# Chunks of h: the first load in unit 30, places in RW and RX, and another order of a pair

### What does this kernel compute?

```python
def reference(L0_attn_x, L0_attn_Wq, L0_attn_Wk, L0_attn_Wv, L0_attn_Wo, L0_ffn_ln_gamma, L0_ffn_ln_beta, L0_ffn_fc1_q, L0_ffn_fc1_scales, L0_ffn_fc1_bias, L0_ffn_fc2_q, L0_ffn_fc2_scales, L0_ffn_fc2_bias):
    ...
            def step(carry, inp):
                kv, z = carry
                qt, kt, vt = inp
                kv = kv + jnp.einsum('bhd,bhe->bhde', kt, vt)
                z = z + kt
                num = jnp.einsum('bhd,bhde->bhe', qt, kv)
                den = jnp.einsum('bhd,bhd->bh', qt, z) + EPS
                return ((kv, z), num / den[..., None])
    ...
            out = jnp.einsum('btd,ed->bte', out, Wo)
    ...
        h = (x - mu) * jax.lax.rsqrt(var + EPS) * ln_gamma + ln_beta
        hf = h.reshape(-1, H)
        w1 = _dequant(fc1_q, fc1_scales, G)
        y = hf @ w1 + fc1_bias
        y = jax.nn.silu(y)
        w2 = _dequant(fc2_q, fc2_scales, G)
        z = y @ w2 + fc2_bias
        return residual + 0.5 * z.reshape(residual.shape)

    x = L0_attn_x
    xn = _layernorm(x, axis=-1)
    s = _L0_attn_ref(xn, L0_attn_Wq, L0_attn_Wk, L0_attn_Wv, L0_attn_Wo)
    g = _silu(_L0_ffn_ref(xn, L0_ffn_ln_gamma, L0_ffn_ln_beta, L0_ffn_fc1_q, L0_ffn_fc1_scales, L0_ffn_fc1_bias, L0_ffn_fc2_q, L0_ffn_fc2_scales, L0_ffn_fc2_bias))
    x = x + s * g
    return x
```

### Which lines change?

The load of chunk 0 and two of the three loads of statistics are issued by SyncE in unit 30, after other waits than before. The chunks' places are no longer two in RW in turn: chunks 4, 6 and 7 go to RX, over blocks 0 and 1 of o after 8 and 16 projection tiles, and the others stay in RW. Each load waits for its own place, and the first block of W1 is loaded after chunk 3, before chunks 6 and 7, the second after chunk 5. VectorE runs the first part of chunk 0 in unit 31, and makes the differences of both chunks of a pair ahead of the low halves of either. ScalarE's positions for the chunks are changed. The loads of the last step share semaphores in fours instead of twos. The functions `load_stats`, `keep_2x`, `keep_h` and `load_w1` are moved up unchanged, as is the rest of `load_h`.

```diff
--- before.py
+++ after.py
@@ -52,7 +52,7 @@
 PD2_O = [12288, 14336]
 RW_N = 19722
 
-XD_O = [0, 4096]
+XD = [(0, 4096), (0, 0), (0, 4096), (0, 0), (1, 0), (0, 4096), (1, 4096), (1, 0)]
 XR_O = 16384
 SE_O = 14336
 
@@ -277,8 +277,8 @@
     return sum(on_dve(i) for i in range(e + 1))
 
 
-AT_A = [3, 4, 9, 11, 17, 19, 24, 26]
-AT_T = [5, 6, 12, 14, 20, 22, 27, 28]
+AT_A = [3, 4, 10, 12, 16, 18, 22, 24]
+AT_T = [5, 6, 13, 14, 19, 20, 25, 26]
 
 
 def build_nc():
@@ -420,7 +420,8 @@
             return po(k, 1, 0, 3584).rearrange("r (m s w) -> r m s w", m=7, s=2)[:, :, lo, :]
 
         def hx(n, o, w):
-            return rw(XD_O[n % 2] + o, w)
+            r, a = XD[n]
+            return rx(a + o, w) if r else rw(a + o, w)
 
         def h_op(n):
 
@@ -529,7 +530,7 @@
-        hxl = [sem("hxl%d" % i) for i in range(2)]
+        hxl = [sem("hxl%d" % i) for i in range(4)]
...
@@ -614,6 +615,54 @@
+            def load_h(n):
+
+                H, k = 1 - n // 4, n % 4
+                if n == 0:
+                    sync.wait_ge(vd, 64)
+                    sync.wait_ge(wlo, NCH)
+                elif n == 1:
+                    sync.wait_ge(qd, NU)
+                    sync.wait_ge(kd, NU)
+                elif n == 4:
+                    sync.wait_ge(wod, 8)
+                elif n == 6:
+                    sync.wait_ge(wod, 16)
+                else:
+                    sync.wait_ge(hlo, {2: 1, 3: 2, 5: 3, 7: 5}[n])
...
@@ -646,6 +695,12 @@
                                    in_=HB[:, 2 * OS_O + 1024 * (u % 2):
                                           2 * OS_O + 1024 * (u % 2) + 1024]
                                    ).then_inc(ost[u % 2], 16)
+                if u == 30:
+                    sync.wait_ge(plo[1], NPA)
+                    sync.wait_ge(st2, 16)
+                    load_stats(1, 0)
+                    load_stats(1, 1)
+                    load_h(0)
                 if p == 7:
 
                     sync.wait_ge(kd, 28 + b + 1)
@@ -657,78 +712,38 @@
                     ).then_inc(orl[b], 16)
 
 
...
-            def load_h(n):
-
-                H, k = 1 - n // 4, n % 4
-                if n == 0:
-                    sync.wait_ge(qd, NU)
-                    sync.wait_ge(kd, NU)
-                elif n == 1:
-                    sync.wait_ge(vd, 64)
-                    sync.wait_ge(wlo, NCH)
-                else:
-                    sync.wait_ge(hlo, n - 1)
...
-            sync.wait_ge(plo[1], NPA)
-            sync.wait_ge(st2, 16)
-            load_stats(1, 0)
-            load_stats(1, 1)
-            load_h(0)
             load_h(1)
             sync.wait_ge(dd, NU)
             load_stats(1, 2)
-            for n in range(8):
-                if n % 2 == 0:
-                    keep_2x(n)
-                    keep_2x(n + 1)
-                if n == 2:
-
-                    sync.wait_ge(hsb, 4)
-                    sync.wait_ge(hmu, 4)
-                    for j in range(3):
-                        load_stats(0, j)
-                sync.wait_ge(hlo, n + 1)
-                if n + 2 < 8:
-                    load_h(n + 2)
-                if n < 4:
-                    keep_h(n)
-                if n >= 6:
-                    for j in range(2):
-                        sync.wait_ge(h2s[j], 16 * 4)
-                        sync.wait_ge(pst[0][j], 16 * (NPA // 2))
-                    load_w1(n - 6)
+            keep_2x(0)
+            keep_2x(1)
+            load_h(2)
+            keep_h(0)
+            load_h(3)
+            keep_h(1)
+            keep_2x(2)
+            load_h(4)
+            keep_2x(3)
+            sync.wait_ge(hmu, 4)
+            for j in range(3):
+                load_stats(0, j)
+            load_h(5)
+            keep_h(2)
+            keep_h(3)
+            for j in range(2):
+                sync.wait_ge(pst[0][j], 16 * (NPA // 2))
+            load_w1(0)
+            keep_2x(4)
+            keep_2x(5)
+            load_h(6)
+            load_h(7)
+            sync.wait_ge(hlo, 6)
+            load_w1(1)
+            keep_2x(6)
+            keep_2x(7)
+            sync.wait_ge(hlo, 8)
+            for j in range(2):
+                sync.wait_ge(h2s[j], 16 * 4)
 
...
@@ -1168,7 +1183,7 @@
 
             def h_first(n):
 
-                vector.wait_ge(hxl[n % 2], 32 * (n // 2 + 1))
+                vector.wait_ge(hxl[n % 4], 32 * (n // 4 + 1))
                 vector.wait_ge(hrl, 32 * (n // 4 + 1))
                 for j in range(2):
                     t = h_rows(n)[j]
@@ -1269,6 +1284,8 @@
                 if nu < NU:
                     max_k(nu)
                 o_lo(u)
+                if u == 31:
+                    h_first(0)
                 if prep_of(u) is not None:
                     p_dequant(prep_of(u), 1)
                 if u == 0:
@@ -1283,17 +1300,17 @@
                     vector.tensor_copy(RW[0:48, RS_O:RS_O + P], bank(6, 0, P)[0:48, :]
                                        ).then_inc(rcp, 1)
             for n in range(0, 8, 2):
-                h_first(n)
                 if n == 0:
                     h_first(n + 1)
                     h_mult(n)
                 else:
+                    h_first(n)
                     h_mult(n)
                     h_first(n + 1)
                 h_mult(n + 1)
                 h_split(n)
+                h_split(n + 1)
                 h_lows(n)
-                h_split(n + 1)
                 h_lows(n + 1)
             vector.tensor_scalar_mul(b2h[:], b2s[:], 0.5).then_inc(b2d, 1)
 
```

More of the change, by code:

```diff
@@ L568, in build_nc @@
         fps = sem("fps")
-        fxl = [sem("fxl%d" % i) for i in range(8)]
+        fxl = [sem("fxl%d" % i) for i in range(4)]
         gsi = sem("gsi")
@@ L616, in keep_prep, with load_stats, keep_2x, keep_h @@
                                    ).then_inc(pst[kind][k % 2], 16)
+            def load_stats(H, j):
+                sync.dma_start(
+                    out=rw(XR_O + 1024 * j, 1024),
+                    in_=st_sc[j:j + 1, 1024 * H:1024 * H + 1024]
+                    .partition_broadcast(P)).then_inc(hr2 if j == 2 else hrl, 16)
+            def load_h(n):
[12 more added lines that the diff above has]
+                    sync.wait_ge(hlo, {2: 1, 3: 2, 5: 3, 7: 5}[n])
+                src = xt.rearrange("(j k r) t -> k r j t", j=2, k=4)[k]
+                t = 1024 * H
+                sync.dma_start(out=hx(n, 512, 1024).rearrange("r (j t) -> r j t", j=2),
+                               in_=src[:, :, t:t + 512]).then_inc(hxl[n % 4], 16)
+                sync.dma_start(
+                    out=hx(n, 0, 3072).rearrange("r (j w) -> r j w", j=2)[:, :, 0:512],
+                    in_=src[:, :, t + 512:t + 1024]).then_inc(hxl[n % 4], 16)
+            def keep_2x(n):
+                H, k = 1 - n // 4, n % 4
+                sync.wait_ge(h2x, n + 1)
+                sync.dma_start(out=r_sc[H, k], in_=hx(n, 2048, 2048)
+                                ).then_inc(h2s[n % 2], 16)
+            def keep_h(n):
+                sync.wait_ge(hlo, n + 1)
+                sync.dma_start(out=h_sc[n], in_=HB[:, 7168 * n:7168 * n + 7168]
+                               ).then_inc(hos[n], 16)
+            def load_w1(g):
+                o = 2 * W1_O[g % 2]
+                i = 2 * (g % NSUB)
+                sync.dma_start(out=WB[:, o:o + 7168].rearrange("r (c w) -> r c w", c=2),
+                               in_=w1_sc[i:i + 2].rearrange("c r w -> r c w")
+                               ).then_inc(w1l[g % 2], 16)
             load_x_rows(0)
@@ L794, in load_last @@
                                in_=xt[n * P:n * P + P, 1024 + TB * blk:1024 + TB * blk + TB]
-                               ).then_inc(fxl[e // 2], 16)
-                sync.dma_start(out=fx(e, 512), in_=s_sc[n, 2 + blk]).then_inc(fxl[e // 2], 16)
+                               ).then_inc(fxl[e // 4], 16)
+                sync.dma_start(out=fx(e, 512), in_=s_sc[n, 2 + blk]).then_inc(fxl[e // 4], 16)
             for j in range(2):
@@ L989, in _ @@
                     gpsimd.wait_ge(gsi, e + 1)
-                    gpsimd.wait_ge(fxl[e // 2], 64)
+                    gpsimd.wait_ge(fxl[e // 4], 128)
                     gpsimd.tensor_tensor(z, z, fx(e, 512), ALU.mult)
@@ L1409, in g_mul @@
                 vector.wait_ge(gsi, e + 1)
-                vector.wait_ge(fxl[e // 2], 64)
+                vector.wait_ge(fxl[e // 4], 128)
                 vector.tensor_tensor(z, z, fx(e, 512), ALU.mult).then_inc(gmu, 1)
```

### What does the profiler show before the change?

The page is one execution under the profiler, slowest core; times in us unless marked ns, Lnnn a source line. Parts: engine busy times, 40 slices in busy tenths (PEclk is TensorE's granted clock), DMA queues, the critical chain, the costliest instruction groups (busy, mean ns, idle before and its releaser), DMA issues.

```text
span 2087.8 us, 36111 instructions; the slowest of 8 cores (2074.8 to 2087.8 us)
## 1 busy us (share of the span) xinstructions
PE 2024.1 (97%) x11141; PEld 1087.1 (52%) x11141; DVE 1332.4 (64%) x2231; ACT 639.0 (31%) x954; POOL 943.5 (45%) x780
## 2 busy tenths in 40 slices
PE   5999999999999999989999999999999999999996
PEld 4766676676776644434444444444444444444443
DVE  6645445445444365847777777777577776767767
ACT  4434334334343233422222222221322122121213
POOL 1038768768678100023544545442534434332346
PEclk9999999999999999999999999999999999999998
DMA  5339989879886769584545444444965545432326
GB/s 175 97 103 226 237 196 247 206 213 227 220 225 195 209 187 266 183 272 125 179 142 179 133 164 154 143 158 120 284 207 151 178 128 185 146 126 82 119 74 196
DMA packets 168264, 368.28 MB, mean 176 GB/s; under 512 B 13920, under 2 KB 92560, under 8 KB 166544
## 3 DMA queue, kind: packets, MB, share of 16 engines
q1 hardware_dynamic: 154832, 334.53, 55.4%
q10 hardware_dynamic: 13248, 31.46, 4.9%
HBM read 263.16 MB, written 102.79 MB: 175 GB/s over the span
## 4 chain that ended last, share of the span: by engine, by line
PE 84%; DMA 6%; DVE 3%; ACT 2%; issue 2%; POOL 1%; DVEq 1%; POOLq 1%; ACTq 0%; SPq 0%
PE PS L1775 21%; PE PS L1776 21%; PE PS L1777 21%; PE PS L1781 14%; DMA RW<-xt 3%; PE PS L1891 2%; PE PS L1846 2%; DMA r_sc<-RW 1%; PE PS L1868 1%; PE PS L1887 1%; DMA RW<-wk 1%; PE PS L1854 1%; PE PS L1956 1%; ACT RH L1590 1%; DMA RW<-w_sc 1%
## 5 line engine op out<-in xcount | busy, mean ns | idle before, releaser
L1309 DVE TENSOR_TENSOR RX<-PS,RX 128x512 f32<-128x512 f32 x912 | 586.5, 685 | 195.7 <-PE PS L1777 191.7
L928 POOL TENSOR_TENSOR RW<-RW 128x512 bf16<-128x512 f32 x221 | 254.9, 1160 | 756.9 <-ACT RW L1706 753.9
L1781 PE MATMUL PS<-RX,RW 128*128 128x512 bf16 x1536 | 347.2, 379 | 2.7 <-ACT RH L1551 2.7
L1775 PE MATMUL PS<-RH,RW 128*128 128x512 bf16 x896 | 340.3, 380 | 9.5 <-DMA RW<-w_sc 9.5
L1776 PE MATMUL PS<-RH,RW 128*128 128x512 bf16 x896 | 340.3, 380 | 0.0
L1777 PE MATMUL PS<-RH,RW 128*128 128x512 bf16 x896 | 340.1, 380 | 0.0
L1775 PE MATMUL PS<-RW,RX 128*128 128x512 bf16 x732 | 277.3, 379 | 1.4 <-POOL RW L928 0.7
L1777 PE MATMUL PS<-RW,RX 128*128 128x512 bf16 x732 | 277.4, 379 | 0.0
L1776 PE MATMUL PS<-RW,RX 128*128 128x512 bf16 x732 | 277.4, 379 | 0.0
L1781 PEld LDWEIGHTS PS<-RX,RW 128*128 128x128 bf16 x1536 | 151.6, 99 | 166.3 <-issue 3.6
L1689 ACT ACTIVATE RW<-RW,b1s 128x512 f32<-128x512 f32 x128 | 92.3, 721 | 472.7 <-DVE RW L1389 469.4
(11 more groups left out here) (132 smaller groups left out, 2788.4 us busy)
## 6 DMA issues: line engine op xcount, KB each, us to landing
RW<-w_sc SPq DMA_DIRECT2D x32, 1792.0 KB, 10.4
RX<-w_sc SPq DMA_DIRECT2D x173, 256.0 KB, 4.3
w_sc<-RH SPq DMA_DIRECT2D x28, 896.0 KB, 5.0
w_sc<-RW SPq DMA_DIRECT2D x24, 896.0 KB, 6.5
RW<-fq SPq DMA_DIRECT2D x39, 512.0 KB, 11.4
RW<-fs SPq DMA_DIRECT2D x39, 512.0 KB, 13.4
RH<-fq SPq DMA_DIRECT2D x25, 512.0 KB, 6.8
RH<-fs SPq DMA_DIRECT2D x25, 512.0 KB, 8.2
```

The lines of the kernel that those rows point to most:

```text
L928: gpsimd.tensor_tensor(y_at(g, j, 1), yt(q[o]), y_at(g, j, 0), ALU.subtract).then_inc(yop, 1)
L1309: vector.tensor_tensor(z, src, z, ALU.add).then_inc(zev, 1)
L1775: tensor.matmul(out, lh, rh_, start=start, stop=False)
L1781: return tensor.matmul(out, ll if i == 2 else lh, rl if i == 1 else rh_, start=start and i == 0, stop=stop and i == 2)
```

### How long did it take before?

| | |
|---|---|
| median of 3 timed runs | 2089.39 us |
| lowest and highest of them | 2088.63 and 2412.57 us |
| the profiled execution's own time | 2089.51 us |
| its span, core 5, the slowest | 2087.8 us |
| spans of the other cores | 2074.8 to 2083.7 us |
| TensorE busy | 2024.1 us, 97% |
| VectorE busy | 1332.4 us, 64% |
| ScalarE busy | 639.0 us, 31% |
| GpSimd busy | 943.5 us, 45% |
| mean DMA rate | 176 GB/s |
| chain that ended last | PE 84%, DMA 6%, DVE 3% |

### What was expected?

TensorE, 97% busy, was taken to bound the kernel, so only its idle time and clock could be won. Terms of -8.5, -1.7 and -1.3 us gave -11.5 us together, hence 2078 us, range 2073 to 2085 us.

### What happened to the run time?

The kernel needs nearly the same time, 0.5% more.

The changed kernel took 2099.85 us, the median of five runs, against 2089.39 us of the kernel before. The ratio is 1.005, 95% interval [1.0032, 1.0067]: 0.5% slower, where a gain of 11.5 us had been forecast. (Runs in which one die had a lower granted clock count in the medians but are left out of every ratio, so a ratio is not quite that of two medians.) In the profiled execution the slowest core is core 1, with a span of 2095.6 us, and the cores lie between 2087.0 and 2095.6 us, where they lay between 2074.8 and 2087.8 us.

What follows compares the result with a forecast made beforehand.

Steps and rivals of the forecast that it cites:

- TensorE's 9.5 us wait for W1 would fall to about 1 us: Before the first feed-forward matmuls: the wait for W1's first block shrinks to a copy of the last projection tile, -8.5 us.
- chunk 0, loaded in unit 30, would start the chunks' chain some 20 us earlier: At the start of the chunks' chain: chunk 0 is there when unit 31 ends, replacing a 25.51 us load issued at 718.44 us.
- the chunks would be done in time for ScalarE's last cast after tile 26: Late in the projection: ScalarE's last cast stands about 26 us before the projection ends at 888 us, so chunks should be ready.
- 1.7 us would come back from the clock: After the wait before the feed-forward matmuls: about eight matmuls take 0.43 instead of 0.22 us at granted clock 0.69, -1.7 us.
- half of the 2.7 us of waits for copies of tiles would go: TensorE's waits for copies of tiles, 2.7 us in all: perhaps half goes, -1.3 us.
- The way to the other side that was named: ScalarE waits at a new position for an unready chunk, four banks fill; a few 2.3 us waits use up the gain, 2092 us.

### Why was the prediction wrong?

The forecast was 2078 us, and 2099.85 us was measured. The step that failed is that the chunks of h would be ready in time at ScalarE's earlier places, since the first of them starts earlier: no term asked what is queued ahead of each load and store that VectorE waits for.

The main cause: ScalarE is in order, and on every core it stood at its new, earlier place for chunk 4's second cast, that of its differences, while VectorE waited for the store of that chunk's first differences. The store took 29.4 us on the slowest core, because the change issues 6400 KB ahead of it in 8 us, W1's first block and two stores of h among them. ScalarE's copies of finished projection tiles stood behind the cast, all four banks filled, and TensorE waited up to 12.4 us in one piece. With W1 and the two stores issued later the same store took 5.0 us, but they delayed the load of chunk 6 and the kernel still took 1.0029 [1.0011, 1.0048] of the time before; with ScalarE's old places alone it took 1.0036 [1.0021, 1.0052]; with both it took 1.0001 [0.999, 1.0012]. So it is the two together, the transfers that delay a chunk and the place that comes too early for it, and the late store of chunk 4 is the largest case.

The steps, one by one:

- That TensorE's 9.5 us wait for W1 would fall to about 1 us: it did, to 1.0 us on every core. But it was read as a fixed cost of the kernel, and only one core had it at that size. In the same execution of the kernel before, cores 1, 3, 4 and 7 waited 1.0 us there: the chunks' end stood so close to the projection's end that the transfers of each core decided whether TensorE waited. Core 7 of the kernel before, span 2075.1 us:

```profile
PE PS L1775 <- ACT RH L1551: 1.0, 1, 1.0
```

  And W1 was not all of the 9.5 us on core 5. Its load was issued at 886.54 us when chunk 6 was done, not the last chunk, as the prediction read it; chunk 7 was done at 895.0 us. ScalarE's last copies of projection tiles, which the first feed-forward matmul needs as well, stood behind chunk 7's cast (ScalarE's timeline of core 5, before):

```profile
890.75 1.90 ACT L1590 CAST RH<-RW 128x2048 bf16<-128x2048 f32 x1 [6.40 <-DVE RW L1207]
...
893.68 0.59 ACT L1551 COPY RH<-PS 128x512 f32<-128x512 f32 x1
```

  They ended at 894.3 us, and the first feed-forward matmul began at 898.12 us, so W1's load alone held it for less than 4 of the 9.5 us; the rest was there for an earlier end of the chunks only. With the transfers issued later and ScalarE's old places, and W1 still ahead of the end of the chunks, one core waited 9.5 us at that spot again, for such a copy.

- That chunk 0, loaded in unit 30, would start the chunks' chain some 20 us earlier: this step failed. The load of 25.51 us that was read as the chain's start is chunk 1's. Chunk 0 was there at 733 us already, 1.5 us after VectorE was free for it. VectorE's first operations on chunks 0, 1 and 2 and its last one on chunk 7 on core 5, before:

```profile
733.20 2.36 DVE L1175 TENSOR_TENSOR RW<-RW 128x1024 f32<-128x1024 f32 x2 [1.48 <-DMA RW<-xt]
...
744.12 2.36 DVE L1175 TENSOR_TENSOR RW<-RW 128x1024 f32<-128x1024 f32 x2 [5.34 <-DMA RW<-xt]
...
776.08 2.36 DVE L1175 TENSOR_TENSOR RW<-RW 128x1024 f32<-128x1024 f32 x2 [1.70 <-DMA RW<-xt]
...
892.75 2.29 DVE L1213 TENSOR_TENSOR RH<-RW,RH 128x2048 bf16<-128x2048 f32 x1 [2.09 <-ACT RH L1590]
```

and the same, with chunk 4's differences, on core 5 after:

```profile
731.21 2.35 DVE L1190 TENSOR_TENSOR RW<-RW 128x1024 f32<-128x1024 f32 x2
...
736.70 2.35 DVE L1190 TENSOR_TENSOR RW<-RW 128x1024 f32<-128x1024 f32 x2
...
773.13 2.36 DVE L1190 TENSOR_TENSOR RW<-RW 128x1024 f32<-128x1024 f32 x2 [10.55 <-DMA RW<-xt]
...
850.72 0.69 DVE L1217 TENSOR_TENSOR RX<-RX 128x512 f32<-128x512 f32 x1 [16.64 <-DMA r_sc<-RX]
...
889.38 4.48 DVE L1228 TENSOR_TENSOR RH<-RX,RH 128x2048 bf16<-128x2048 f32 x2
```

  Chunk 0 starts 2.0 us earlier, chunk 1 7.4 us, and chunk 2 only 3.0 us, since VectorE then waits 10.55 us for its load. Chunk 7 ends 1.1 us earlier (893.9 against 895.0 us), and on the mean of the eight cores 5.5 us later. At chunks 2 and 4 it is the transfers that set the pace here: what is issued earlier delays what comes next.

- That the chunks would be done in time for ScalarE's last cast after tile 26: this failed with it, and with it the forecast. From chunk 4 on the places were moved forward by one or two tiles, 5 to 10 us, for chunks that the transfers brought forward by less, or later. The places alone, in the kernel before, made it 1.0012 [1.0002, 1.0022] of its time.

- That 1.7 us would come back from the clock, 0.69 after the old wait, with eight matmuls of 0.43 us: the rows bear the size out, and it cut the other way, as the longer wait brought a lower clock with it in its new place (0.82 from 848 to 886 us on core 1, where the three tiles behind the wait took 17.59 us and the three ahead of it 15.70 us). The Trainium skill, in "TensorE: Matmul & The Clock Gate", section "What's actually happening", says that the array's clock has two levels, 1.2 and 2.4 GHz; the trace agrees, with matmuls of 0.43 us, then of 0.22 us, behind the old wait.

- That half of the 2.7 us of waits for copies of tiles would go: these waits grew instead, to 16.3 us on the slowest core.

- The way to the other side that was named, ScalarE held up at a new place and the banks full, is what happened. Its size was taken from a wait of 2.3 us that the kernel before already had, and 2092 us from a few such; it was one of 12.4 us, and 2099.85 us. No term of the sum asked what was queued ahead of each store and load that VectorE waits for.

The Trainium skill, in "DMA: Bandwidth & Descriptors", section "Queues, rings and completion order", says that on each DMA engine the descriptors of a ring are consumed in the order in which they were queued. By that, the descriptors of a store come behind those of all that SyncE has issued before it and that has not been consumed. This case agrees, with 28.3 to 30.1 us on the eight cores behind 6400 KB issued in 8 us, 17.4 to 22.8 us behind 4608 KB (W1's block issued later) and 4.6 to 5.7 us behind 1024 KB (the two stores of h later as well), for the same 1024 KB.

### What carries over to other kernels?

Before a transfer is issued earlier, ask which small one comes behind it in the same queue and who waits for that: here loading W1's block early, which nothing needed yet, together with two stores delayed by 24 us a store that held up three engines in turn. Putting them later only moved the backlog to the next chunk, so the question is to be asked again for each new order. An in-order engine that serves the bottleneck should reach a producer's result late rather than early. What its buffers give as slack is what is free at that moment: four banks are three tiles of work at most, 15.7 us here, but only 7.3 us of it was left when ScalarE began to wait for chunk 4. And read the wait that is to be won on all cores before it enters a sum: the slowest core's 9.5 us was not there on four of eight.

### What was not expected of the hardware?

The same store of 1024 KB from SBUF to DRAM took from 4.6 to 33.0 us from issue to landing, mainly by what was issued ahead of it. That is not all of it: behind the same 6400 KB it took 28.3 to 30.1 us in the changed kernel and 29.8 to 33.0 us in the one with ScalarE's old places. Cores that run the same program at the same time differed by up to 13 us before the change (2074.8 and 2087.8 us), nearly all of it in the waits of this one stage (1.0 against 12.2 us). In several runs one core of a pair waited longer than its neighbour: with W1 loaded later, the even cores took 2085.6 to 2087.7 us and the odd ones 2077.0 to 2080.0 us. Why they differ was not tried, and stays open.
